# Gathers of GpSimd replaced by row loads of SyncE and ScalarE, in both layers of a graph kernel

**Profiler page.** The page is one execution under the profiler, slowest core; times in us unless marked ns, Lnnn a source line. Parts: engine busy times, 40 slices in busy tenths (PEclk is TensorE's granted clock), DMA queues, the critical chain, the costliest instruction groups (busy, mean ns, idle before and its releaser), DMA issues.

```text
span 5035.0 us, 43409 instructions
## 1 busy us (share of the span) xinstructions
PE 2060.1 (41%) x10559; PEld 1710.0 (34%) x10559; DVE 2555.6 (51%) x4266; ACT 252.9 (5%) x644; POOL 3051.0 (61%) x3231
## 2 busy tenths in 40 slices
PE   2344444444444443444433433433433433433434
PEld 1233332323333232333332333333333333333333
DVE  1244444444444444454455556555556556555555
ACT  0000000000000000000010000000000000000000
POOL 6266666666665666565626666666666666666664
PEclk6566666666666666666665555555555555555555
DMA  5233443333344333334425555555555555555554
GB/s 135 75 102 103 115 114 100 103 98 110 99 115 112 102 102 98 107 101 114 114 71 193 187 180 187 187 176 187 188 179 187 188 179 188 188 176 186 188 178 132
DMA packets 359060, 710.61 MB, mean 141 GB/s; under 512 B 128675, under 2 KB 215972, under 8 KB 345828
## 3 DMA queue, kind: packets, MB, share of 16 engines
q0 software_dynamic: 128960, 323.63, 23.3%
q1 hardware_dynamic: 184200, 355.51, 21.1%
q10 hardware_dynamic: 45852, 30.97, 2.0%
HBM read 682.05 MB, written 27.79 MB: 141 GB/s over the span
## 4 chain that ended last, share of the span: by engine, by line
another core or an unknown queue 37%; issue 20%; DVE 16%; DVEq 15%; PE 7%; ACT 2%; DMA 1%; SPq 1%; ACTq 0%; POOL 0%; POOLq 0%
DVEq L1616 4%; DVE psum L1607 4%; DVEq L1620 4%; DVE work L1521 4%; PE psum L710 3%; DVEq L1628 1%; DVEq L1579 1%; DVEq L1230 1%; PE psum L717 1%; ACT work L831 1%; DVE psum L1617 1%; DVEq L1228 1%; DVEq L1232 1%; ACT work L866 0%
## 5 line engine op out<-in xcount | busy, mean ns | idle before, releaser
L595 POOL DMA_INDIRECT ring<-x_table,idx_all x1584 | 1497.8, 946 | 1002.0 <-issue 452.4
L1369 POOL DMA_INDIRECT ring<-kv_table,den_cols x1516 | 1432.9, 945 | 799.6 <-issue 433.2
L1404 PE MATMUL psum<-work,ring 128*128 128x42 f32 x3200 | 706.3, 419 | 428.4 <-issue 407.6
L1404 PEld LDWEIGHTS psum<-work,ring 128*128 128x128 f32 x3200 | 690.7, 332 | 457.6 <-issue 435.3
L710 PE MATMUL psum<-work 128*42 128x132 f32 x3232 | 601.0, 362 | 91.0 <-issue 77.7
L1397 PE MATMUL psum<-ring,work 126*128 126x128 bf16 x1616 | 190.6, 312 | 1056.5 <-DVE ring L1613 1036.7
L710 PEld LDWEIGHTS psum<-work 128*42 128x42 f32 x3232 | 491.9, 160 | 167.1 <-issue 90.6
L1397 PEld LDWEIGHTS psum<-ring,work 126*128 126x128 bf16 x1616 | 164.0, 146 | 1071.8 <-DVE ring L1613 1051.8
L1531 DVE TENSOR_TENSOR sumT<-sumT,psum 128x42 f32 x202 | 39.1, 194 | 845.8 <-remote 842.6
L954 DVE TENSOR_TENSOR work<-dst_pair,psum 126x1024 bf16<-126x1024 int32 x204 | 249.1, 1221 | 212.9 <-issue 141.7
L1066 DVE TENSOR_TENSOR sumT<-sumT,psum 128x42 f32 x202 | 40.2, 199 | 482.7 <-PE psum L718 424.4
(11 more groups left out here) (214 smaller groups left out, 2098.9 us busy)
## 6 DMA issues: line engine op xcount, KB each, us to landing
dst_pair<-dst_row_dram SPq DMA_DIRECT2D x204, 512.0 KB
dst_pair<-dst_row_dram SPq DMA_DIRECT2D x101, 1024.0 KB
ring<-ea_dram SPq DMA_DIRECT2D x101, 1024.0 KB
ring<-x_table,idx_all POOLq DMA_INDIRECT x1584
ring<-kv_table,den_cols POOLq DMA_INDIRECT x1516
ea_pair<-ea_turned_dram SPq DMA_DIRECT2D x102, 128.0 KB
kv_table<-work ACTq DMA_DIRECT2D x16, 512.0 KB
ring<-q_table SPq DMA_DIRECT2D x202, 31.5 KB
```

The source lines that it names most:

```text
L595: pool.indirect_dma_start(x_rows[:, h * CHUNK_TILES + t, :], None, k["x_table"], bass.IndirectOffsetOnAxis(idx[h][:, t:t + 1], 0))\
L1369: pool.indirect_dma_start(kv[p % BUFS][:, t, :], None, k["kv_table"][0:NODES + WIN, :], bass.IndirectOffsetOnAxis(index[:, tile:tile + 1], ...
L1404: last = pe.matmul(sum_ps[u], message[e][:, u * GROUP + t, :], onehot[e][:, u * GROUP + t, :], start=t == 0, stop=t == GROUP - 1)
```

**Timings so far.**

- measured, median of 3 (range): 5028.32 us (5027.56 to 5035.48)
- the profiled execution's own time, and its span: 5036.82 us, 5035.0 us
- busy: GpSimd, VectorE, TensorE (matmul): 3051.0 us (61%), 2555.6 us (51%), 2060.1 us (41%)
- busy: ScalarE: 252.9 us (5%)
- gathers of the first layer on GpSimd: x1584, 1497.8 us busy, 1002.0 us idle before
- gathers of the second layer (all but its first chunk): x1516, 1432.9 us busy, 799.6 us idle before
- mean granted TensorE clock: 0.573

**Task.**

```python
x = layernorm(x + L0(x, edge_attr_16, edge_index))      # graph attention, 4 heads
x = layernorm(x + L1(x, edge_attr_128, edge_index, w))  # edge-weighted q.k, 8 heads

# L0
xl = x @ W_lin.T
alpha = leaky_relu(score_src[src] + score_dst[dst] + score_edge)
e = exp(alpha - segment_max(alpha, dst)[dst])
out = segment_sum(xl[src] * (e / segment_sum(e, dst)[dst]), dst)   # then bias, + x, layernorm, elu

# L1
alpha = sum(q[dst] * w_ij * k[src], per head) / 4 * cutoff
out = segment_sum(alpha * v[src], dst)
```

**Patch.** In each chunk but the first of the first layer, one tile (number 75 of 96) is not gathered by GpSimd: SyncE loads its 128 rows with one DMA a row, 6 rows behind each group's loads and the last 56 behind the chunk's. In the second layer tile 95 of each full chunk is loaded row by row by ScalarE, and tile 47 of each chunk but the first by SyncE, 22 rows behind a pair's loads. These two go to side buffers, from which ScalarE copies them to the pair's buffer. VectorE waits for the rows or the copies as well. The diff, cut to its core (index arrays, semaphores, credits and counters are left out):

```diff
+SIDE_CHUNKS = CHUNKS - 1
+SIDE_TILE = CHUNK_TILES - 1
+SIDE_PARTS = 4
+SYNC_TILE = SIDE_TILE // 2
+FETCHED = LAST_TILES - 1
+FETCH_A_GROUP = 6
...
+    FIRST_ROWS = CHUNK_GROUPS * FETCH_A_GROUP
...
+        row_regs = [sp.alloc_register(f"sp_row0{u}") for u in range(4 * FETCH_A_GROUP)]
+
+        def load_indices(s, first_row, rows):
+            sp.reg_load(row_regs[:rows], k["fetched_idx"][0:1, bass.DynSlice(s * P - P + first_row, rows)])
+
+        def fetch(s, t, u):
+            row = sp.snap(row_regs[u], min_val=0, max_val=NODES - 1)
+            sp.dma_start(x_rows[t:t + 1, bass.DynSlice(s % 2 * CHUNK_TILES + FETCHED, 1), :].rearrange("p o w -> p (o w)"),
+                         k["x_table"][bass.DynSlice(row, 1), :]).then_inc(fetched[0 if t < FIRST_ROWS else 1], 16)
+
+        def group_loads(s, v, group, start, u):
+            sp.wait_ge(dst_used, 2 * v + u + 1)
+            sp.dma_start(dst_all[u], k["dst_row"][0:1, bass.DynSlice((s * CHUNK_GROUPS + group) * GP, GP)]
+                         .to_broadcast([P, GP])).then_inc(dst_in[u], 16)
+            sp.wait_ge(scores_added, 2 * v + u + 1)
+            sp.dma_start(ai_win[:, group * (ROWS + HEADS0):group * (ROWS + HEADS0) + HEADS0],
+                         k["ai_table"][bass.DynSlice(start, WIN), :, :].rearrange("n s h -> (n s) h")).then_inc(ai_in[u], 16)
+
+        def chunk(s, fetching):
 
             sp.wait_ge(runs_used, s + 1)
...
+                for i in range(HALF // 2):
+                    if fetching:
+                        load_indices(s, 4 * i * FETCH_A_GROUP, 4 * FETCH_A_GROUP)
                     for e in range(2):
                         v = sp.snap(visit)
-                        first_group = s * CHUNK_GROUPS + 4 * i + 2 * e
+                        group = 4 * i + 2 * e
                         sp.wait_ge(ea_used, v + 1)
-                        sp.dma_start(ea_pair[e], k["ea_turned"][bass.DynSlice(first_group, 2), :, :]
+                        sp.dma_start(ea_pair[e], k["ea_turned"][bass.DynSlice(s * CHUNK_GROUPS + group, 2), :, :]
                                      .rearrange("g p e -> p g e")).then_inc(ea_in[e], 16)
-                        starts = window_starts(sp, regs, k["base_sb"], first_group, r)
+                        starts = window_starts(sp, regs, k["base_sb"], s * CHUNK_GROUPS + group, r)
                         for u in range(2):
-                            sp.wait_ge(dst_used, 2 * v + u + 1)
-                            sp.dma_start(dst_all[u], k["dst_row"][0:1, bass.DynSlice((first_group + u) * GP, GP)]
-                                         .to_broadcast([P, GP])).then_inc(dst_in[u], 16)
-                            sp.wait_ge(scores_added, 2 * v + u + 1)
-                            sp.dma_start(ai_win[:, bass.DynSlice((4 * i + 2 * e + u) * (ROWS + HEADS0), HEADS0)],
-                                         k["ai_table"][bass.DynSlice(starts[u], WIN), :, :].rearrange("n s h -> (n s) h"))\
-                              .then_inc(ai_in[u], 16)
+                            group_loads(s, v, group + u, starts[u], u)
+                            if fetching and i == e == u == 0:
+                                wait_here(sp, dve_to_pe, STEPS * s - STEPS + 1, sp_gate)
+                            if fetching:
+                                for n in range(FETCH_A_GROUP):
+                                    fetch(s, (group + u) * FETCH_A_GROUP + n, (2 * e + u) * FETCH_A_GROUP + n)
                         sp.reg_add(visit, visit, 1)
+
+        def fetch_rest(s):
+            for first in range(FIRST_ROWS, P, len(row_regs)):
+                rows = min(len(row_regs), P - first)
+                load_indices(s, first, rows)
+                for u in range(rows):
+                    fetch(s, first + u, u)
 
         sp.wait_ge(zeros_set, 1)
         sp.wait_ge(k["ai_out"], 16)
-        chunk(0)
+        chunk(0, False)
+        sp.wait_ge(k["fetched_idx_in"], 16)
         with sp.Fori(1, CHUNKS) as s:
             next_indices(s)
-            chunk(s)
+            chunk(s, True)
             finish(s - 1)
+            fetch_rest(s)
         finish(CHUNKS - 1, FIN_LAST)
...
+                if t == FETCHED and not first:
+                    continue
...
+            for i in range(2):
+                wait_here(dve, fetched[i], dve.snap(fetch_due[i]), dve_gate)
             dve.wait_ge(chunk_ready, s + 1)
...
+    SIDE_BUF = (CHUNK_PAIRS - 1) % BUFS
+    ROWS_A_PAIR = -(-P // CHUNK_PAIRS)
...
+        def fetch_rows(c, first_row):
+            rows = min(ROWS_A_PAIR, P - first_row)
+            sp.reg_load(row_regs[:rows], k["sync_idx"][0:1, bass.DynSlice(c * P + first_row, rows)])
+            for u in range(rows):
+                t = first_row + u
+                row = sp.snap(row_regs[u], min_val=0, max_val=NODES - 1)
+                sp.dma_start(sync_side[t:t + 1, :], k["kv_table"][bass.DynSlice(row, 1), :])\
+                  .then_inc(sync_in[t // SIDE_ROWS], 16)
+
+        def chunk(c, pairs, older=False, newer=False):
...
+                if i < 2 and older:
+                    fetch_rows(c - 1, (CHUNK_PAIRS - 2 + i) * ROWS_A_PAIR)
+                    if i == 1:
+                        sp.reg_add(sync_done, sync_done, 1)
+                if i >= 2 and newer:
+                    if i == 2:
+                        wait_here(sp, sync_copied, sp.snap(sync_done) + 1, sp_gate)
+                    fetch_rows(c, (i - 2) * ROWS_A_PAIR)
...
-                if tile >= TILES:
+                if tile >= TILES or (tile % CHUNK_TILES == SIDE_TILE and tile < SIDE_CHUNKS * CHUNK_TILES):
+                    continue
+                if tile % CHUNK_TILES == SYNC_TILE and tile >= CHUNK_TILES:
                     continue
...
+        def fetch_side(c):
+            wait_here(act, side_copied, act.snap(side_done) + 1, act_gate)
+            for t in range(P):
+                if t % SIDE_ROWS == 0:
+                    act.reg_load(row_regs, k["side_idx"][0:1, bass.DynSlice(c * P + t, SIDE_ROWS)])
+                row = act.snap(row_regs[t % SIDE_ROWS], min_val=0, max_val=NODES - 1)
+                act.dma_start(side[t:t + 1, :], k["kv_table"][bass.DynSlice(row, 1), :]).then_inc(side_in[t // SIDE_ROWS], 16)
+
+        def copy_side(c):
+            wait_here(act, msg_made, act.snap(done) + (c * CHUNK_PAIRS + CHUNK_PAIRS), act_gate)
+            for i in range(SIDE_PARTS):
+                wait_here(act, side_in[i], act.snap(side_done) * (16 * SIDE_ROWS) + 16 * SIDE_ROWS, act_gate)
+            act.activation(kv[(CHUNK_PAIRS - 1) % BUFS][:, PAIR_TILES - 1, :], side, ACT.Copy).then_inc(side_copied, 1)
+            act.reg_add(side_done, side_done, 1)
+
+        def copy_sync_side(c):
+            wait_here(act, msg_made, act.snap(done) + c * CHUNK_PAIRS + BUFS, act_gate)
+            for i in range(SIDE_PARTS):
+                wait_here(act, sync_in[i], act.snap(sync_done) * (16 * SIDE_ROWS) + 16 * SIDE_ROWS, act_gate)
+            act.activation(kv[SIDE_BUF][:, PAIR_TILES - 1, :], sync_side, ACT.Copy).then_inc(sync_copied, 1)
+            act.reg_add(sync_done, sync_done, 1)
...
         with act.Fori(0, passes) as r:
-            with act.Fori(0, CHUNKS - 1) as s:
+            fetch_side(0)
+            copy_side(0)
+            with act.Fori(0, CHUNKS - 2) as s:
+                copy_sync_side(s + 1)
                 finish(s, s * CHUNK_PAIRS + CHUNK_PAIRS)
+                fetch_side(s + 1)
+                copy_side(s + 1)
+            copy_sync_side(CHUNKS - 1)
+            finish(CHUNKS - 2, (CHUNKS - 1) * CHUNK_PAIRS)
             finish(CHUNKS - 1, PAIRS, FIN_LAST)
...
-                dve.wait_ge(kv_in[buf], 16 * PAIR_TILES * ((long_uses if buf == 0 else short_uses) + i // BUFS + 1))
+                if buf == SIDE_BUF:
+                    by_sync = i + 1 == BUFS and not first_chunk
+                    by_side = i + 1 == CHUNK_PAIRS
+                    dve.wait_ge(kv_in[buf], side_rows + 16 * (PAIR_TILES * (i // BUFS + 1) - by_side - (not first_chunk)))
+                    if by_sync:
+                        wait_here(dve, sync_copied, dve.snap(sync_due) + 2, dve_gate)
+                    if by_side:
+                        wait_here(dve, side_copied, dve.snap(side_due) + 2, dve_gate)
```

More of the change, by code:

```diff
@@ L97, in wait_here, with program @@
     eng.sem_inc(gate, 1)
-def program(nc, xT, xpad, src_idx0, src_tile, dst_tile, dst_row, dst_runs, base_rep, last_rep, base_row,
+def program(nc, xT, xpad, src_idx0, fetched_src, src_tile, side_src, sync_src, dst_tile, dst_row, dst_runs, base_rep, last_rep, base_row,
             ea_turned, ea, ew, w_linT, w_lin, att, w_edge, att_edge, wqkvT, rows, fin_row, ident, iota, node_of, own_tile, sel, sel_heads, fold,
@@ L131, in program @@
     idx1 = den_cols[:, 0:GROUPS1 * GROUP].bitcast(I32)
+    side_idx, sync_idx = (den_cols[0:1, GROUPS1 * GROUP + i * SIDE_CHUNKS * P:GROUPS1 * GROUP + (i + 1) * SIDE_CHUNKS * P].bitcast(I32)
+                          for i in range(2))
```

(103 more changed lines are left out.)

**Effect.** Slower: a run takes 33.6% more time than it did.

The kernel with the change takes 6717.73 us (median of 9, 6694.56 to 6749.74), the one before 5026.89 us in the same comparison (median of 10): a ratio of 1.3359, 95% interval 1.3333 to 1.3384. It is 34% slower, 1691 us. The profiled execution has a span of 6743.7 us.

What follows compares the result with a forecast made beforehand. The second layer was taken as bound by a VectorE-TensorE ring, with GpSimd waiting in both layers. Gains of 0 us and about 12 us of delays, plus small VectorE waits, gave 5040 us, between 4985 and 5110.

Steps and rivals of the forecast that it cites:

- The price of a row: SyncE's issues take about 0.4 us each, so 6 rows are some 2.4 us and a pair's 12 rows 5 us.
- How much gets through: First layer: of the delay to VectorE's destinations, 0.1 to 0.2 us a pair gets through, 96 pairs, about 12 us slower.
- The rows behind the chunk: First layer: the forecast priced 12 rows a pair at 5 us and gave no separate cost for the last 56.
- The second layer was taken as free: Second layer: the two tiles a chunk return nothing, and no cost was named for their row loads.
- GpSimd waits, so fewer gathers return nothing: Second layer: GpSimd waited 3.89 us for the sums, so one 1.25 us gather fewer only lengthens that wait; gain 0 us.
- a ring of VectorE and TensorE: Second layer: each pair closes a ring between these engines; VectorE gets sums begun at 3500.98 at 3515.62, after 10.29 us idle.
- Slower: Whole kernel: slower by over 0.2% had chance 0.42, against 0.33 for within 0.2% and 0.25 for faster.
- The rival that was named: GpSimd's gathers hold chunks back in both layers: 60 us gained at most, about 4970 us; faster by over 0.2% had 0.25.
- 60 us had been the bound: Most to gain if GpSimd set the pace: 20 us in the first layer, 40 us in the second, at 1.25 us a gather.

**Why the prediction was wrong.**

**The main cause.** The change makes SyncE and ScalarE issue 128 transfers of one row in place of one gather, and each takes up 0.9 to 1.25 us of the issuing engine (mean). With the same three tiles left out by GpSimd but loaded in blocks of consecutive rows, same copies and waits, the kernel took 4904.64 us against 4979.86 us before (ratio 0.9849). With the rows it took 6717.73 us against 5026.89 us (ratio 1.3359). So the loss is the rows issued one by one, and not the tiles moved, the copies or the waits.

**The price of a row.** The forecast took 0.4 us for each row, the duration that the trace of before shows for a single issue. That is the time of the transfer instruction alone, for other transfers. In a run of rows there are register instructions between them, the issue itself can be longer (0.69 us at the median in the first layer), and there are gaps. Six rows of the first layer took 7.67 us on SyncE, not 2.4 us:

```profile
2010.97 7.67 SPq L555 DMA_DIRECT2D ring<-x_table  x6
2018.74 0.36 SPq L560 DMA_DIRECT2D dst_pair<-dst_row_dram  x1
```

Over the whole run the mean from one row to the next that follows it directly is 1.25 us there, and 0.93 us (SyncE) and 0.99 us (ScalarE) in the second layer. Half of the rows of the second layer do come at about the forecast's 0.4 us (medians 0.42 and 0.40 us); what it missed there are the gaps, since about a quarter of them come over 1.2 us after the one before. With constant addresses the means fell to 1.04, 0.68 and 0.51 us, and the kernel took 5545.19 us against 5027.09 us (ratio 1.1031), with as many packets moved (398060, against 398252 with the change). So it is not the traffic of many small transfers.

**How much gets through.** The forecast saw that SyncE has little room in the first layer, and that a late load of destinations stalls VectorE; the mechanism was right. It then let 0.1 to 0.2 us a pair through, 12 us in all. With the first layer's rows alone the kernel took 6141.41 us against 4979.86 us, 1162 us more, or 12 us in each of 96 pairs. At the forecast's 0.4 us the 128 rows of a chunk are 51 us, and seem to fit into the 146 us that a chunk took (mean of 16). In the trace of the change they take 156 us and the loads of their indices 9 us, which is already more than the chunk; SyncE's other loads and register instructions take 54 us on top, 219 us in all, and that is what a chunk takes. An engine that is asked for more than a period sets the period, and then a late load is not absorbed in part, as the forecast had it, but gets through whole.

**The rows behind the chunk were left out.** The 72 rows beside the groups were counted, the last 56 were not. Before, SyncE issued nothing from 1489.12 us to the turn of the chunk at 1545.06 us, 56 us; the 56 rows took 1.43 us each, about 80 us. VectorE stood 40 us a chunk for them:

```profile
DVE score L1030 <- DMA ring<-x_table: 642.3, 16, 43.5
```

**The second layer was taken as free.** The forecast gave the row loads there no cost. SyncE's 22 rows a pair take 19 us, the load of their indices 3 us and its other work 5 us, 27 us for a pair of 23.6 us, and the q windows came late: with these rows alone the kernel took 5293.24 us against 4979.86 us, 313 us more. ScalarE is idle 95% of the time, but its work is a ring: 124 us of rows, copy, 22 us to the next sums, 17 us to the finish step, 169 us with the small steps between, against the 142 us of a chunk. With its rows alone the kernel took 5401.05 us, 421 us more. A low busy share says little on an engine whose queue is to be filled with issues, since the page does not count issues as busy.

**"GpSimd waits, so fewer gathers return nothing" was wrong too.** It did not matter for the outcome, but it is the error to learn from. GpSimd waited 3.9 us in each pair for TensorE's sums, and VectorE 10.3 us, and this was read as a ring of VectorE and TensorE that GpSimd only follows. With one gather left out in each pair of the second layer of the kernel before, it took 4865.48 us against 5027.09 us (ratio 0.9681), 1.6 us a pair. What goes with the late sums: the matmuls are recorded for 7.05 us, and VectorE starts on the result 14.6 us after their start when ten gathers run beside them (median; 89 of the 92 pairs before in which VectorE waited for the sums). With nine beside them, one gather left out, it is 12.9 us (80 pairs). In the kernel with the change GpSimd is often idle, and with no gather beside them it is 7.2 us (12 of the 15 pairs in which VectorE waited). GpSimd gets the same signal early too, as the timeline of a pair with no gather beside the sums shows:

```profile
4609.20 0.94 POOL L1459 DMA_INDIRECT ring<-kv_table,den_cols  x1 [0.30 <-issue]
...
4611.27 7.05 PE L1494 MATMUL psum<-work,ring 128*128 128x42 f32 x32 [4.31 <-DVE ring L1767]
4619.15 0.94 POOL L1459 DMA_INDIRECT ring<-kv_table,den_cols  x1 [9.01 <-PE psum L1494]
```

The last gather before it starts 2 us ahead of the sums, and GpSimd, which waits for the sums, goes on 7.9 us after their start. In the kernel before it went on 15.3 us after it (3500.98 to 3516.30). So a pair was 16 gathers of 1.25 us and a pause in which the sums came through, 3.6 us beyond the usual 0.3 us between gathers: 23.6 us, and GpSimd did set the pace, though it seemed to wait. With 15 gathers the pause is 3.0 us and the sum 18.75 + 3.0 = 21.75 us, measured 21.8 us. The sign that was overlooked: the sums' records began at 3500.98 us and lasted 7.05 us, so they ended at 3508.03 us, and VectorE's wait for them at 3515.62 us, 7.6 us later, with "remote" as its releaser and not TensorE.

**What held.** Slower was put at 0.42, the likeliest of the three. But the forecast of 5040 us and the upper end of 5110 us were far from 6718 us. The rival that was named, GpSimd holding the chunks back, is true of the second layer. With the tiles in blocks the kernel was 75 us faster, where 60 us had been the bound: some 48 us came in the second layer and not 40, as a gather there is worth the 1.6 us above, and 27 us in the first layer, where 20 us had been the bound, from a cause that was not tried. The rows buried it.

**What stays open.** Why a signal of TensorE comes late beside gathers was not tried. Nor is it shown what the gaps between rows are: of the rows that follow each other directly, 19 to 25% come over 1.2 us after the one before, and 14 to 25% with constant addresses. In such a stretch the register instructions are slow as well: in the kernel with the change, from 2005 to 2010 us, several in a row took SyncE some 0.7 us each, where they take under 0.1 us between the rows just before. The instruction queue moved 309 packets, against 35 before, 36 with blocks and 117 with constant addresses. The Trainium skill, "Runtime: NRT & Kernel Launch", section "Instruction fetch mechanics", says that an engine's instructions are refilled in blocks, and that a jump out of the window forces a fetch; the packets agree that more was fetched, but no run here shows that the gaps are that fetching.

**What to carry to other kernels.**

Before work is moved to a queue engine, add up that engine's own time for a whole period, issues and register instructions included, at the mean spacing of a run of issues, gaps included, and not at the duration of a single one; if the sum is above the period, that is the new time. A gather of 128 rows by one instruction took 1.25 us of GpSimd's time; as 128 row transfers it kept the issuing queue 126 us (ScalarE) to 208 us (SyncE in the first layer, its other loads between them) from first to last. And an engine that waits for a signal in each round may still set the pace: leave one of its operations out and see whether the round gets shorter.

**What the hardware showed that was not expected.**

- The size and shape of a transfer change the cost of its issue. A row of 544 bytes became 16 packets (32770 more on SyncE's queue for 2048 rows with the first layer's rows alone) and its issue took 0.69 us (median); a row of 1 KB became 2 packets (4098 more for 2048) and took 0.23 us. The two also differ in that the first has a computed destination, and which of the two costs the time was not tried.
- VectorE started on the result of TensorE's sums 7.2 us after their start with no gather beside them, and 14.6 us with ten, 2.8 to 3.5 us after the end of the last gather before GpSimd's pause. With SyncE's rows alone, seven and eight gathers gave 11.3 us (three pairs) and 12.4 us (one pair).
- The granted TensorE clock of the first layer fell from 0.65 to 0.57 with the change (400 to 2500 us before, 400 to 3700 us after), between its levels of 1.2 and 2.4 GHz (0.50 and 1); TensorE was busy with matmuls for 45% of that stretch before and 35% after. In the second layer the clock was 0.50 in both.
